# Value scores of the first attention with keys as the stationary operand, and dependent VectorE steps issued one at a time

**Profiler page.** How to read it: one execution, slowest core, us unless ns; L and a number is a source line. 1 busy time by engine, 2 the same in 40 slices (tenths; PEclk the granted TensorE clock), 3 DMA queues, 4 the chain that set the end, 5 groups by cost and what they waited for, 6 DMA issues and landing times.

```text
span 1653.1 us, 33672 instructions
## 1 busy us (share of the span) xinstructions
PE 1549.1 (94%) x10014; PEld 1055.0 (64%) x10171; DVE 1476.4 (89%) x4624; ACT 1202.6 (73%) x3951; POOL 977.8 (59%) x1432
## 2 busy tenths in 40 slices
PE   4768999999999999999999999999999999999988
PEld 2445666666666666666666667666666666666654
DVE  3766999999999999999999999999999999999876
ACT  3434777777777777777877777777777777777776
POOL 2212665666666566566666656665565666556557
PEclk8677999999999999999999999999999999999999
DMA  4420000000000000000000000000000000000000
GB/s 119 121 66 17 17 19 15 17 11 14 19 19 19 15 17 11 14 19 19 19 15 19 9 14 19 19 19 17 17 10 14 19 19 19 18 12 6 11 2 4
DMA packets 87133, 36.02 MB, mean 22 GB/s; under 512 B 29672, under 2 KB 86952, under 8 KB 86952
## 3 DMA queue, kind: packets, MB, share of 16 engines
q1 hardware_dynamic: 70312, 25.48, 6.8%
q10 hardware_dynamic: 16640, 8.39, 1.9%
HBM read 19.16 MB, written 2.10 MB: 13 GB/s over the span
## 4 chain that ended last, share of the span: by engine, by line
PE 48%; DVE 30%; issue 8%; ACT 6%; POOL 5%; DMA 2%; SPq 1%; POOLq 0%; DVEq 0%; ACTq 0%
PE psC L293 33%; PE psA L293 8%; DVE TE L1450 7%; PE psB L293 6%; DVE nmB L1317 4%; DVE nmA L1204 3%; DVE PTB L1324 2%; ACT PS L769 2%; DVE yl L1416 2%; DVE bdA L1226 2%; ACT TE L769 2%; POOL accO L1709 1%; POOL TE L1693 1%; DVE gt L1369 1%; DVE gt L1367 1%
## 5 line engine op out<-in xcount | busy, mean ns | idle before, releaser
L769 ACT ACTIVATE TE<-psC,gate 128x128 f32<-128x128 f32 x1024 | 295.8, 392 | 40.7 <-POOL v_sb L1697 35.9
L769 ACT ACTIVATE TE<-psC,gateO 128x128 f32<-128x128 f32 x1024 | 287.5, 370 | 38.4 <-PE psC L293 31.5
L1450 DVE SCALAR_TENSOR_TENSOR TE<-psC,gateO,TE 128x128 f32<-128x128 f32 x1024 | 284.6, 343 | 17.3 <-ACT TE L769 15.1
L1450 DVE SCALAR_TENSOR_TENSOR TE<-psC,gate,TE 128x128 f32<-128x128 f32 x1024 | 285.1, 344 | 15.8 <-PE psC L293 9.2
L293 PE MATMUL psC<-Vh,xTh 128*128 128x512 f32 x512 | 264.3, 516 | 18.7 <-ACT PS L769 11.3
L1693 POOL TENSOR_TENSOR TE<-TE 128x256 f32<-128x256 f32 x256 | 190.6, 745 | 146.0 <-DVE TE L1450 145.3
L293 PE MATMUL psC<-Oh,ch 128*128 128x512 f32 x512 | 274.0, 535 | 0.6 <-DVE TE L1450 0.4
L1709 POOL TENSOR_TENSOR accO<-accO,TE 128x512 f32<-128x512 f32 x192 | 245.8, 1280 | 20.2 <-DVE TE L1450 1.7
L1663 POOL TENSOR_SCALAR_AFFINE_SELECT PTA<-PTA 128x512 f32<-128x512 f32 x128 | 82.6, 647 | 205.6 <-ACT PTA L769 204.8
L293 PE MATMUL psC<-Vh,xTl 128*128 128x512 f32 x512 | 202.0, 395 | 0.0
L293 PE MATMUL psC<-Oh,cl 128*128 128x512 f32 x512 | 200.2, 391 | 0.0
(11 more groups left out here) (234 smaller groups left out, 3850.7 us busy)
## 6 DMA issues: line engine op xcount, KB each, us to landing
bdB<-Ks SPq DMA_DIRECT2D x128, 64.0 KB, 2.0
bdA<-QKb SPq DMA_DIRECT2D x128, 32.0 KB, 1.9
raw<-in_L_ffn_v_w ACTq DMA_DIRECT2D x8, 512.0 KB, 4.4
raw<-in_L_ffn_o_w ACTq DMA_DIRECT2D x8, 512.0 KB, 4.8
x_sb<-in_x SPq DMA_DIRECT2D x32, 64.0 KB, 1.8
ctx_sb<-in_ctx SPq DMA_DIRECT2D x32, 64.0 KB, 2.0
mrow_i<-in_mask_BxS_if SPq DMA_DIRECT2D x32, 64.0 KB, 3.2
bias_sb<-in_mask_Bx1xSxS_ff SPq DMA_DIRECT2D x32, 64.0 KB, 2.1
```

The costliest lines, as they stand in the source:

```text
L769: return A.activation(o, i, func, **kw)
L1450: m = V.scalar_tensor_tensor(TE[:, i, e], psC[:, p, e * P:(e + 1) * P], gates[:, e:e + 1], TE[:, i, e], ALU.mult, ALU.add)
```

**Timings so far.**

- time, median of 3 runs (lowest, highest): 1651.72 us (1650.36, 1654.63)
- the profiled execution: time, span: 1655.13 us, 1653.1 us
- TensorE busy: 1549.1 us (94%)
- VectorE busy: 1476.4 us (89%)
- ScalarE busy: 1202.6 us (73%)
- GpSimd busy: 977.8 us (59%)
- chain that ended last: TensorE 48%, VectorE 30%, issue 8%, ScalarE 6%, GpSimd 5%

**Computes.**

```python
def _attention(q, k, v, mask):                       # layer 0, heads of 8
    scores = jnp.einsum('bhqd,bhkd->bhqk', q, k) * scale
    scores = jnp.where(causal[None, None] & (mask[:, None, None, :] > 0), scores, -jnp.inf)
    p = jax.nn.softmax(scores, axis=-1)
    return jnp.einsum('bhqk,bhkd->bhqd', p, v)
...
x = x + xattn0(layernorm(x), ctx, ctx, mask)         # stage A
x = x + ffn0(layernorm(x))                           # stage A
x = x + xattn1(layernorm(x), ctx, bias)              # stage B
# stage C: switch-head attention
gate_v, gate_o = top2_sigmoid_gates(xn, sel_v_w), top2_sigmoid_gates(xn, sel_o_w)
v = jnp.einsum('bshep,bshe->bhsp', jnp.einsum('bsd,hedp->bshep', xn, v_w), gate_v)
att = jax.nn.softmax(jnp.einsum('bhqp,bhkp->bhqk', q, k) * SCALE, axis=-1)
ctx = jnp.einsum('bhqk,bhkp->bqhp', att, v)
x = x + jnp.einsum('bshep,hepd->bsd', ctx[:, :, :, None, :] * gate_o[..., None], o_w)
```

**Modification.** The second scores of stage A swap their operands. For each block of keys `bdA[:, t, j]`, which is still in place from the first scores, one 128-column matmul is made with the keys as stationary operand and `Q2` as moving operand, 16 in all in place of four of 512 columns. VectorE no longer copies the queries into `bdA`, and `a_scores2` waits for `Q2` alone. The functions that issued a chain of small dependent operations now take an index and issue one operation (`spread`, `a_maxt`, `a_attend`, `a_first`, `a_top`, `a_routed`, `b_attend`, `c_weights`, the choice and the sharing of the gates on VectorE; `a_shared` and `c_context` on ScalarE; `c_gates`, `values` and `result` on GpSimd), and the lists of all engines are arranged anew with those pieces spread among others. The number of batches that are in the pipeline stays the same, with the indices shifted by one.

```diff
@@ tensor @@
             def a_scores2(b, t):
                 if b not in BATCHES:
                     return
+                pe.wait_ge(a_q2, b + 1)
                 if t == 0:
-                    pe.wait_ge(a_qd, b + 1)
                     pe.wait_ge(a_nm, 4 * b + 4)
-                elif t == 1:
-                    pe.wait_ge(a_q2, b + 1)
-                else:
+                elif t >= 2:
                     pe.wait_ge(a_e, 4 * b + t - 1)
-                mm(heads_of(psA[:, (t + 1) % 2, :]), Kb[:, t, :], bdA[:, t]).then_inc(a_s2, 1)
+                for j in range(NJ):
+                    m = mm(psA[:, (t + 1) % 2, j * P:(j + 1) * P], bdA[:, t, j, :], Q2[:, t, :])
+                m.then_inc(a_s2, 1)
 
@@ vector @@
-            def spread(x, stats, mv, rstd, s, b):
-                V.bn_stats(stats[:], x).then_inc(s, 1)
-                dve.wait_ge(s, 4 * b + 1)
-                V.bn_aggr(mv[:], stats[:]).then_inc(s, 1)
-                dve.wait_ge(s, 4 * b + 2)
-                V.tensor_scalar(rstd[:], mv[:, 1:2], EPS, None, ALU.add).then_inc(s, 1)
+            def spread(x, stats, mv, rstd, s, b, n):
+                dve.wait_ge(s, 4 * b + n)
+                if n == 0:
+                    V.bn_stats(stats[:], x).then_inc(s, 1)
+                elif n == 1:
+                    V.bn_aggr(mv[:], stats[:]).then_inc(s, 1)
+                else:
+                    V.tensor_scalar(rstd[:], mv[:, 1:2], EPS, None, ALU.add).then_inc(s, 1)
 
...
                 dve.wait_ge(a_mtr, b + 1)
+                dve.wait_ge(a_s2, 4 * b)
                 V.tensor_tensor(Q2[:], heads_of(psA[:, 0, :]), Qb, ALU.add).then_inc(a_q2, 1)
-                dve.wait_ge(a_q2, b + 1)
-                dve.wait_ge(a_s, 4 * b + 4)
-                for j in range(NJ):
-                    rows = slice(SLOT * j, SLOT * (j + 1))
-                    m = V.tensor_copy(bdA[rows, :, j, :], Q2[rows])
-                m.then_inc(a_qd, 1)
...
+            def c_choice(b, n):
+                if b not in BATCHES:
+                    return
+                dve.wait_ge(c_g, NG * b + n)
+                src, top, dst = (gp, m1, first) if n < 6 else (gp2, m2, second)
+                if n == 0:
+                    dve.wait_ge(c_ge, b + 1)
+                    dve.wait_ge(c_gate, 3 * b)
+                    dve.wait_ge(s_const, EARLIER)
+                    V.tensor_scalar(flat(gp[:]), flat(gp[:]), -1.0, -1.0, ALU.mult, ALU.add).then_inc(c_g, 1)
+                elif n == 6:
+                    V.scalar_tensor_tensor(flat(gp2[:]), flat(first[:]), TAKEN, flat(gp[:]), ALU.mult, ALU.add).then_inc(c_g, 1)
+                elif n in (1, 7):
+                    V.tensor_reduce(top, src[:], AX_X, ALU.max).then_inc(c_g, 1)
+                elif n in (2, 8):
+                    V.tensor_tensor(gt[:], src[:], along(top, NE), ALU.is_equal).then_inc(c_g, 1)
+                elif n in (3, 9):
+                    V.tensor_tensor(gt[:], gt[:], over_heads(earlier[:], 2 * H1), ALU.mult).then_inc(c_g, 1)
+                elif n in (4, 10):
+                    V.tensor_reduce(r1[:], gt[:], AX_X, ALU.max).then_inc(c_g, 1)
+                else:
+                    V.tensor_tensor(dst[:], gt[:], along(r1[:], NE), ALU.is_equal).then_inc(c_g, 1)
...
+            def c_share(b, n):
...
+                dve.wait_ge(c_g, NG * b + 12)
+                dve.wait_ge(c_sh, NS * b + min(n, 5))
+                if n == 0:
+                    V.reciprocal(both, both).then_inc(c_sh, 1)
+                elif n == 1:
+                    V.tensor_tensor(gsum[:], m1, m2, ALU.add).then_inc(c_sh, 1)
+                elif n == 2:
+                    V.tensor_scalar(gsum[:], gsum[:], -1e-9, None, ALU.min).then_inc(c_sh, 1)
+                elif n == 3:
+                    V.reciprocal(gsum[:], gsum[:]).then_inc(c_sh, 1)
+                elif n == 4:
+                    dve.wait_ge(s_switch, 48)
+                    V.tensor_scalar(gsum[:], gsum[:], rs[:], None, ALU.mult).then_inc(c_sh, 1)
+                else:
+                    m = best2[:, n - 5]
+                    V.tensor_tensor(m, m, gsum[:], ALU.mult).then_inc(c_sh, 1)
...
             def period(i):
...
+                b_max(i - 3, 0)
+                c_norm(i - 4)
+                b_less(i - 3, 0)
+                outputs(i - 6, 6)
+                if i == 2:
+                    selectors()
+                a_max(i - 2, 0)
+                b_max(i - 3, 1)
+                a_max(i - 2, 1)
+                b_less(i - 3, 1)
+                outputs(i - 6, 7)
+                a_max(i - 2, 2)
+                a_max(i - 2, 3)
+                a_maxt(i - 2, 0)
+                a_maxt(i - 2, 1)
+                b_max(i - 3, 2)
+                c_xl_(i - 4)
                 if i == 3:
-                    selectors()
-                a_max(i - 3, 0)
-                a_max(i - 3, 1)
-                c_norm(i - 5)
-                b_max(i - 4, 1)
-                a_max(i - 3, 2)
-                b_less(i - 4, 1)
-                a_max(i - 3, 3)
-                c_xl_(i - 5)
-                b_max(i - 4, 2)
-                a_maxt(i - 3)
-                b_less(i - 4, 2)
-                c_weights(i - 6)
-                a_withmax(i - 3)
-                b_max(i - 4, 3)
-                b_less(i - 4, 3)
-                c_products(i - 5, 0)
-                values(i - 6, 0)
-                c_products(i - 5, 1)
-                c_first(i - 5)
-                c_max(i - 5, 0)
-                values(i - 6, 1)
-                c_max(i - 5, 1)
-                if i == 4:
                     cut(9)
+                b_max(i - 3, 3)
+                a_withmax(i - 2)
+                b_less(i - 3, 2)
+                c_choice(i - 4, 0)
+                c_choice(i - 4, 1)
+                b_less(i - 3, 3)
+                c_choice(i - 4, 2)
+                c_products(i - 4, 0)
+                values(i - 5, 0)
+                c_products(i - 4, 1)
+                c_max(i - 4, 0)
+                c_choice(i - 4, 3)
+                c_choice(i - 4, 4)
+                c_max(i - 4, 1)
+                values(i - 5, 1)
+                c_choice(i - 4, 5)
+                c_choice(i - 4, 6)
+                c_choice(i - 4, 7)
+                if i == 3:
                     cut(10)
-                b_attend(i - 4)
-                if i == 3:
+                    cut(11)
+                b_attend(i - 3, 0)
+                c_choice(i - 4, 8)
+                if i == 2:
                     cut(0)
                     cut(1)
-                a_attend(i - 3)
-                c_second(i - 5)
-                values(i - 6, 2)
-                values(i - 6, 3)
-                values(i - 6, 4)
+                a_attend(i - 2, 0)
+                a_attend(i - 2, 1)
+                values(i - 5, 2)
+                c_choice(i - 4, 9)
+                b_attend(i - 3, 1)
+                values(i - 5, 3)
+                c_choice(i - 4, 10)
+                if i == 2:
+                    cut(2)
                 if i == 3:
-                    cut(2)
-                if i == 4:
-                    cut(11)
-                a_first(i - 3)
-                values(i - 6, 5)
-                if i == 4:
                     cut(12)
-                a_norm2(i - 3)
-                values(i - 6, 6)
-                b_third(i - 4)
-                values(i - 6, 7)
-                if i == 3:
-                    cut(3)
-                b_keys(i - 3)
-                if i == 4:
-                    cut(13)
-                a_top(i - 3)
+                a_first(i - 2, 0)
+                values(i - 5, 4)
+                a_first(i - 2, 1)
```

More of the change, by code:

```diff
@@ L747, in period @@
[L747 to L755, removed]
+                outputs(i - 6, 2, 0)
+                a_queries(i - 2)
+                a_keys(i - 2)
+                outputs(i - 6, 3, 1)
+                b_values(i - 3)
+                outputs(i - 6, 3, 0)
@@ new lines, in period @@
+                b_xt(i - 3)
+                outputs(i - 6, 4, 1)
+                outputs(i - 6, 4, 0)
+                b_queries(i - 3)
+                outputs(i - 6, 5, 1)
+                outputs(i - 6, 5, 0)
+                outputs(i - 6, 6, 1)
+                b_scores(i - 3, 0)
+                outputs(i - 6, 6, 0)
+                c_trans(i - 5, 0)
+                a_values(i - 2)
+                if i == 2:
+                    selectors()
+                a_scores(i - 2, 0)
+                outputs(i - 6, 7, 1)
@@ new lines, in period @@
+                b_scores(i - 3, 1)
+                c_xt(i - 4)
+                a_scores(i - 2, 1)
+                b_trans(i - 3, 0)
+                a_scores(i - 2, 2)
+                outputs(i - 6, 7, 0)
+                c_trans(i - 5, 1)
+                a_scores(i - 2, 3)
+                b_trans(i - 3, 1)
+                b_scores(i - 3, 2)
+                values(i - 5, 0, 1)
+                c_logits(i - 4)
+                if i == 2:
+                    products()
```

(276 more changed lines are left out.)

395 lines of the change are left out of this document (109 added, 286 removed).

**Estimate beforehand.** The prediction took TensorE and VectorE as both close to their limit in a 48.05 us period, with TensorE taking over; 1.8 us saved over 32 batches, 58 us, with fill and drain unchanged, gave 1594 us, range 1560 to 1645 us.

**After the run.** Run time went down by 3.6%.

| | before | after |
|---|---|---|
| time, median (lowest, highest) | 1652.47 us (1650.36, 1654.63) | 1593.6 us (1592.65, 1595.02) |
| ratio to before, 95% interval | | 0.9644 [0.9628, 0.9661] |
| span of the profiled execution | 1653.1 us | 1590.9 us |

A forecast was written before the change was run, and what follows sets the result against it.

The forecast's parts named there:

- Two engines near their limits, TensorE taking over before all of VectorE's saving is realized: Steady part: TensorE busy 46.93 and VectorE 45.16 of 48 us; TensorE becomes the limit before the 4.2 us are realized.
- TensorE's work does not change with the swap: Second scores on TensorE: four 128-column matmuls take 0.22 us, about one 512-column matmul's 0.23 us, so no change.
- VectorE loses 4.2 us of work per batch, 1.2 us of it copies and 3.0 us latency of dependent steps: VectorE, per batch: four bdA copies removed, 1.2 us; 23 fewer dependent neighbours at 0.13 us each, 3.0 us.
- 1.8 us of the saving reach the period, 58 us in all: Steady period: 1.8 us of VectorE's saving shortens each batch, times 32 gives 58 us.
- the 2.4 us counted in VectorE's half of the period: Attention half, where the chain runs through VectorE: about 2.4 us of the 4.2 us saving lies there.
- Fill and drain do not change: Start and end of the pipeline: its depth stays, so fill and drain should not change.
- The strongest way to a slower time, a piece set ahead of what it must wait for: New lists stall all four engines once per batch; 1 us net per period ends at 1684 us; slower given 0.11.

**Why the total came out as predicted, and its parts did not.**

The main cause of the outcome, 1593.6 us where 1594 us were forecast: VectorE is off the chain of the steady part, and TensorE's own work sets a period of 46.56 us in place of 48.05 us. About half of the 59 us is the swap of the operands of the second scores. Alone in the kernel before it saved 31 us (1621.03 us); taken out of the kernel after it cost 28 us (1621.65 us). The other half is the rearranged lists with separated steps: without the swap they saved 31 us. In the period the swap is the larger cause, with 1.0 to 1.1 of the 1.49 us; the lists bring 0.4 to 0.5 us there and most of what was gained outside the steady part.

- **Two engines near their limits, TensorE taking over before all of VectorE's saving is realized.** Right. VectorE's busy time fell by 3.6 us per period, from 45.2 to 41.6 us, the period by 1.49 us, and the chain of waits over 800 to 1200 us is TensorE to 99%. TensorE's busy time fell from 46.9 to 46.2 us of a period, so it had hidden some idle time, as the forecast said. With four matmuls fewer (0.92 us) the period fell by 0.44 us more, to 46.12 us, where GpSimd's sums and ScalarE's exponentials enter the chain.
- **TensorE's work does not change with the swap.** Right: sixteen 128-column matmuls take 0.84 us, and four of 512 columns took 0.92 us.
- **VectorE loses 4.2 us of work per batch, 1.2 us of it copies and 3.0 us latency of dependent steps.** The sum was near (3.6 us of busy time measured), but the split misled. The swap took 1.8 us from VectorE and not 1.2 us, as steps of the gate choice that had run beside GpSimd operations became shorter (0.50, 0.77 and 0.70 us fell to 0.22, 0.29 and 0.29 us). The lists took the other 1.8 us, where 3.0 us were forecast. The swap alone brought the period to 46.93 us, 1.12 of the 1.49 us; the forecast gave the copies the smaller share. And the copies stood between the folded queries and the second scores: put back in the kernel after, with 5 us of slack in VectorE, they still cost 0.98 us per period. There the place on the path counted, and not the amount of work.
- **1.8 us of the saving reach the period, 58 us in all.** Too large by a fifth: 1.49 us reached it, 41.6 us over 28 periods. The 1.8 us was a guess below the 2.4 us counted in VectorE's half of the period, and no row gave it.
- **Fill and drain do not change.** This step failed. The fill up to the third batch fell by 11.3 us and the part after the 31st by 9.3 us, a third of the gain. With the swap alone they changed by −4.7 and +2.3 us; with the new lists and the old copies by −8.8 and −10.6 us. So they belong in the main to the lists; changes of 2 to 5 us are within the scatter of single executions (those of the kernel before took 1645.85 to 1654.63 us). The first batch came no earlier (89.6 and 89.5 us); the second and third followed closer behind it, while the granted clock of TensorE from 140 to 160 us was 1.00 and not 0.64. It was 0.83 with the swap alone and 1.00 with the new lists and the old copies.
- **The total.** Its agreement to 0.4 us is luck. Over all 32 batches 1.49 us each make 48 us, 10 us less than the forecast 58 us, and the fill and the end gave some 11 us that it had put at nothing. The two errors cancelled.
- **The strongest way to a slower time, a piece set ahead of what it must wait for.** It did not happen in the change. But two near relatives show the danger is real: with VectorE's chains joined in the new lists the kernel took 1737.04 us, or 1713.6 us with the gate chains at their old places, 3.8 to 4.65 us more per period for an estimated 2.6 us of added latency. In the first, steps of VectorE stretched beside GpSimd operations add 3.6 us of work per batch; in the second it is in the main the place of whole chains ahead of what other engines wait for.

What stays open: how the last 0.37 us per period and the 20 us of fill and drain divide between the separation of steps and the order of large pieces. The old lists with separated steps were not run. The joined kernels measure the separation only within lists that were laid for it, and their loss of 120 to 143 us isn't a part of the 59 us. Nor was it isolated which piece shortens the fill, or whether the earlier clock is a cause of it or follows from the denser work. In the kernel before, how much of the swap's 31 us is the copies and how much the steps no longer stretched was not parted; in the new lists, where putting the copies back stretched none of these steps, the copies cost 28 us.

**What to carry to other kernels.**

Ask of an operation what stands right behind it: four copies of 0.3 us between a producer and the matmuls that wait for it were worth 28 us, while VectorE as a whole had slack. Look whether an operand that already lies in the needed form can take the other side of the matmul. When an engine loses work, count with the next engine's limit, look for a second circuit close behind it, and estimate the fill and the drain apart from the period. Look at what runs beside a small VectorE operation before its length is taken as fixed. A chain of small dependent steps costs little if its steps stand among independent work, and its whole length if another engine waits for what stands behind it.

**What the runs showed of the hardware.**

- Behind a VectorE operation of 0.29 us, one that depends on it started 0.33 us after its start, and one that does not 0.20 us after it.
- Some small VectorE operations on SBUF ended with the GpSimd operation beside them: 0.85 us to 1052.33 beside one that ended at 1052.29, 1.22 us to 1054.07 beside one to 1054.04, where 0.17 and 0.23 us are usual; a reduction with one source, beside a GpSimd addition, kept its 0.29 us. The Trainium skill, GPSIMD Engine Reference, Specifications, says that GpSimd shares its SBUF interfaces with VectorE and contends with VectorE's instructions that read two SBUF inputs or run in a two-port mode; the traces agree: two 128x128 steps with two SBUF inputs took 0.77 and 0.70 us in the kernel before and 0.29 us each in the kernel with the swap alone. The contention was read from neighbouring rows and not tested by itself.
- Bf16 matmuls of 128 columns, each with stationary data of its own, took 0.053 us each (8 in 0.42 us) at the granted clock of 1.00, which is 2.4 GHz. The Trainium skill, TensorE: Matmul & The Clock Gate, Back-to-back issue gap, gives some 81 ns for a 128-column matmul in a stream of weight loads and matmuls and 131 ns for one of 512 columns; the traces here have 53 ns and about 230 ns, and the measurement decides: by an estimate from the page's figures the sixteen small matmuls would have cost 0.8 us more than the four large ones, by the trace they cost nothing more.
